# Second set of experts in two in-place passes within the network's block, and a new VectorE order in attention

## Chip, cores, metric

One NeuronCore of one Trainium2 chip (trn2) runs the whole program in one launch. The metric is the device time of an execution in microseconds; before the change the median of three executions is 2441.99 us (2441.07 to 2443.05).

## What is computed

The input is 4096 tokens of width 512, as (4, 1024, 512). Three stages act on the rows in turn, each behind a layer norm and with a residual:

```python
x = x + 0.5 * _L0_ffn_ref(_layernorm(x), gate_w, W, atoms, expert_atom_weights, importance, mask_idx)
x = x + _L0_attn_ref(_layernorm(x), norm1_w, wq, ..., w_gate, w_up, w_down)
x = x + 0.5 * _L0_ffn_ref(_layernorm(x), gate_w, W, atoms, expert_atom_weights, importance, mask_idx)
```

`_L0_ffn_ref` is a mixture of 8 experts: logits `xt @ gate_w.T`, the best two experts for each token, a softmax over the two, and for expert e a dense matrix of 512x512, which is `W` plus sparse values of its own; the two results are added with their weights. `_L0_attn_ref` is gated linear attention over chunks of 64 tokens (8 heads), then a network `silu(h2 @ w_gate) * (h2 @ w_up) @ w_down` of hidden width 1408. Matrix products of full precision are made of three passes over operands that are split in a high and a low part (`split_matmul`, L796).

## The kernel before

Each stage of the program is a `Phase` with its own buffers, semaphores and code for every engine; its end is a barrier of all engines and a clearing of its semaphores. The order on each engine is the order in which the code is written, and loops are unrolled by hand. The stages are `sparse_places`, `router` r1, `experts` e1, `attention`, `swiglu`, `experts` e2 and `combine` c2.

`attention` runs over 32 tiles of 128 tokens, software-pipelined: in one `step(i)` every engine works on parts of tiles i-2 to i+3 (the letters j = i-1, n = i+1, m = i+2). On VectorE (DVE) the step holds, in this order around the change: `x1` of tile m (the sum of the two experts' rows and x, L1355), `ls` of n (log sigmoid, L1360, waits for ScalarE's `lz`), `dp`, `sbd` and `state` of i (L1365, L1370, L1376), the mask (L1383), `ogT` (L1386), `gs` (L1390), then the statistics of `x1` (L1393 to L1398), `y`, `t1`, `t2` (L1401 to L1405), `h` (L1408, behind GpSimd's two powers at L1214 and L1216) and `x2` (L1413). On TensorE (PE) the projection to q and k writes the PSUM tile that `state` reads, so it waits for `state`; the transposes of `h` (L1439) wait for `h`.

`swiglu` holds the network's weights in SBUF (`arena`) and runs over 8 spans of 512 tokens with 11 chunks of the hidden width each: products for gate and up, Silu on ScalarE (L1756), product, split, product down. Beside span s the second router works on the rows of span s-1: layer norm (L1808 to L1824), transposes, logits, `choose` (the best two), `count` (a matmul that counts rows per expert) and `place`; GpSimd (POOL) then scatters each normed row to the buffer `dispatched`, in its two experts' regions (L1707, 8 indirect DMAs per span). Behind the last span the router's work on it stands alone, then SyncE (SP) writes 8 tiles of zeros behind the experts' rows (L1678), and a table of 72 blocks of 128 rows is computed (expert and first row of each). The softmax is taken once at the end (`ACT.Exp`, L1767), and `row_of` gives for each token where its two results will lie.

`experts` takes the 72 blocks: SP loads a block (L828), PE transposes it (L851), ScalarE (ACT) and DVE split it (L894, L887), PE multiplies by the expert's matrix, ACT copies the result out of PSUM (L899) and SP stores it to `routed` (L833). `combine` then gathers, for each of 32 tiles of tokens, two tiles of rows of `routed`:

```python
def gather(j, r, *_):
    pool.wait_ge(used, j + 1)
    pool.tensor_copy(idx[r][:].unsqueeze(2), row_of[:, :, bass.ds(j, 1)]).then_inc(idx_in, 1)
    pool.wait_ge(idx_in, j + 1)
    pool.sem_inc(ordered, 1)
    for k in range(2):
        pool.indirect_dma_start(y[r][k], None, routed, ...).then_inc(y_in[r], 16)
```

DVE adds each with its weight to the row of x (L995, L999), and SP stores the tile to the output (L970).

## Time and profile before

| | |
|---|---|
| median of 3 executions | 2441.99 us (2441.07 to 2443.05) |
| profiled execution, its own time | 2439.24 us |
| its span, first to last instruction | 2437.4 us |
| PE / DVE / ACT / POOL busy | 1981.9 / 1040.0 / 661.4 / 549.1 us |
| TensorE's mean granted clock | 0.913 of full speed |
| DMA | 308.20 MB, 126 GB/s over the span |

The profiled execution took 1.84 us more than its span (start and end around the instructions) and is 2.75 us below the median. Busy times are averages over stages that have different limits: from 300 to 500 us (e1), from 560 to 1215 us (attention), from 1247 to 2030 us (network with router), from 2080 to 2317 us (e2), and from 2320 us to the end (c2), where PE does nothing.

### The profile page before, as it was taken

The numbers are of one execution on the slowest core, as the hardware profiler recorded it, in microseconds if no ns is written. First come the engines' busy times: TensorE is split into PE (matmuls) and PEld (weight loads), VectorE is DVE, ScalarE is ACT, GpSimd is POOL, SyncE is SP. The second block draws the span as 40 slices with busy tenths as digits, with TensorE's granted clock in tenths as the row PEclk, the third lists the DMA queues.
The fourth block names the chain that finished last, engine by engine and source line by source line (L and its number), as shares of the span: only waits on it lengthen the run. The fifth ranks groups of instructions, "written<-read, shape, count | busy, mean of one in ns | idle before, by whom it ended". The sixth has DMA issues, their size and how long they took to land. (4 is left out here: it accounts for less than half of the span.)

```text
span 2437.4 us, 35287 instructions
## 1 busy us (share of the span) xinstructions
PE 1981.9 (81%) x10873; PEld 1576.2 (65%) x10874; DVE 1040.0 (43%) x2221; ACT 661.4 (27%) x1249; POOL 549.1 (23%) x650
## 2 busy tenths in 40 slices
PE   6523499948999999999869999999999994899900
PEld 4311388836777777777648877877877873678800
DVE  5538522225666666666534232322322324122234
ACT  1213333333333333333334111111111111233300
POOL 0664111112333333333200010110100102000065
PEclk9756699979999999999979999999999996899955
DMA  5466577751222222222143120211202155566476
GB/s 194 94 216 228 163 246 246 245 174 35 79 78 77 78 77 77 77 77 74 48 133 127 52 104 1 104 53 52 104 23 83 69 182 215 164 198 194 161 236 219
DMA packets 179114, 308.20 MB, mean 126 GB/s; under 512 B 24635, under 2 KB 69884, under 8 KB 178316
## 3 DMA queue, kind: packets, MB, share of 16 engines
q1 hardware_dynamic: 146900, 216.72, 27.1%
q0 software_dynamic: 32128, 90.33, 11.7%
q8 instruction: 54, 0.88, 0.2%
q14 instruction: 32, 0.26, 0.0%
HBM read 164.13 MB, written 142.87 MB: 126 GB/s over the span
## 5 line engine op out<-in xcount | busy, mean ns | idle before, releaser
L796 PE MATMUL ff_ps_g<-ff_hh,arena 128*128 128x512 f32 x1056 | 268.0, 402 | 16.3 <-DMA ff_hh<-h2T 10.3
L887 DVE TENSOR_TENSOR e_xT<-e_ps_T,e_xT 128x512 fp32r<-128x512 f32 x144 | 99.6, 692 | 378.7 <-ACT e_xT L894 378.7
L796 PE MATMUL ff_acc<-arena,ff_aT 128*128 128x512 f32 x1056 | 260.6, 396 | 0.0
L796 PE MATMUL ff_ps_u<-ff_hh,arena 128*128 128x512 f32 x1056 | 260.5, 395 | 0.0
L1870 DVE TENSOR_TENSOR ff_act<-ff_ps_u,ff_sg 128x512 f32<-128x512 f32 x88 | 60.9, 692 | 424.4 <-PE ff_ps_u L796 376.1
L796 PEld LDWEIGHTS ff_ps_g<-ff_hh,arena 128*128 128x128 f32 x1056 | 196.2, 190 | 64.7 <-issue 19.5
L796 PEld LDWEIGHTS ff_acc<-arena,ff_aT 128*128 128x128 f32 x1056 | 198.3, 188 | 48.0
L796 PEld LDWEIGHTS ff_ps_u<-ff_hh,arena 128*128 128x128 f32 x1056 | 197.9, 187 | 48.5
L796 PE MATMUL e_ps_y<-arena,e_xT 128*128 x864 | 217.2, 400 | 4.0 <-ACT e_yt L899 2.6
L796 PE MATMUL e_ps_y<-M,e_xT 128*128 x864 | 218.2, 402 | 1.2 <-DVE e_xT L887 0.5
L1707 POOL DMA_INDIRECT dispatched<-ff_bt,ff_sent x64 | 62.9, 982 | 530.4 <-DVE ff_sent L1859 491.3
L796 PEld LDWEIGHTS e_ps_y<-arena,e_xT 128*128 128x128 f32 x864 | 158.4, 189 | 36.8 <-issue 6.1
L796 PEld LDWEIGHTS e_ps_y<-M,e_xT 128*128 128x128 f32 x864 | 159.2, 190 | 33.8 <-issue 2.3
L899 ACT COPY e_yt<-e_ps_y 128x512 f32<-128x512 f32 x144 | 84.5, 587 | 312.8 <-PE e_ps_y L796 312.8
L1759 ACT CAST ff_aT<-ff_act 128x512 fp32r<-128x512 f32 x88 | 54.7, 621 | 277.0 <-DVE ff_act L1870 241.6
L1756 ACT ACTIVATE ff_sg<-ff_ps_g 128x512 f32<-128x512 f32 x88 | 52.7, 599 | 272.1 <-PE ff_ps_g L796 272.1
L796 PE MATMUL at_ps_qk<-at_w,at_hT 128*128 128x512 f32 x384 | 98.0, 404 | 23.8 <-DVE at_state L1376 23.8
L851 PEld LDWEIGHTS e_ps_T<-ident_r,e_xt 128*128 128x128 f32 x576 | 65.1, 141 | 70.2 <-DMA e_xt<-dispatched 50.8
L851 PE MATMUL e_ps_T<-ident_r,e_xt 128*128 128x128 f32 x576 | 66.8, 240 | 50.6 <-DMA e_xt<-dispatched 50.5
L796 PE MATMUL at_ps_four<-at_w,at_ogT 128*128 128x512 f32 x384 | 98.0, 405 | 3.5 <-DVE at_ogT L1386 3.5
L796 PE MATMUL at_ps_zg<-at_w,at_hT 128*128 128x512 f32 x384 | 100.3, 411 | 0.0
L796 PEld LDWEIGHTS at_ps_qk<-at_w,at_hT 128*128 128x128 f32 x384 | 69.8, 188 | 44.3 <-DVE at_state L1376 29.8
(344 smaller groups left out, 3031.4 us busy)
## 6 DMA issues: line engine op xcount, KB each, us to landing
e_xt<-dispatched SPq DMA_DIRECT2D x144, 256.0 KB, 2.7
routed<-e_yt SPq DMA_DIRECT2D x144, 256.0 KB, 2.3
m_store<-M POOLq DMA_DIRECT2D x64, 256.0 KB, 2.8
h2T<-at_h2T SPq DMA_DIRECT2D x32, 512.0 KB, 3.5
ff_hh<-h2T SPq DMA_DIRECT2D x8, 2048.0 KB, 10.1
arena<-m_store SPq DMA_DIRECT2D x8, 2048.0 KB, 8.1
table<-sp_zero SPq DMA_DIRECT2D x4, 2048.0 KB, 19.0
r_xn<-in_L_attn_x_dram SPq DMA_DIRECT2D x8, 1024.0 KB, 6.7
```

Of the source, the lines that this page charges most:

```text
L796: m = pe.matmul(out, lhs[a], rhs[b], start=first and n == 0, stop=last and n == 2)
L851: m = pe.transpose(ps_T[r % 2][:, kc, :].bitcast(F32R), xt[r][:, kc * P:(kc + 1) * P], cst["ident_r"][:])
L887: dve.tensor_tensor(xT[u][1][:], ps_T[u][:], xT[u][0][:].bitcast(F32), ALU.subtract).then_inc(low, 1)
L899: act.copy(yt[u][:], ps_y[u][:]).then_inc(y_ready, 1)
L1707: pool.indirect_dma_start(dispatched, bass.IndirectOffsetOnAxis(ap=sent[u][:, k, t:t + 1], axis=0), bt[u][:, t, :], None).then_inc(gone[u] ...
L1756: act.activation(sg[:], ps_g[:], ACT.Silu).then_inc(silu_s, 1)
L1759: act.copy(aT[b][0][:], act_f[:]).then_inc(high, 1)
L1870: dve.tensor_tensor(act_f[:], ps_u[:], sg[:], ALU.mult).then_inc(act_s, 1)
```

## The change

Three things change.

1. **Attention, DVE's order.** The statistics of `x1` come right behind `x1`, `ls` moves from ahead of `dp` to between `sbd` and `state`, and `gs` moves from behind `ogT` to behind `t2`. No instruction is added or removed.
2. **Router in the network's block.** First and second choices have regions of their own (2 x 8 instead of 8) in a buffer `slots`, whose rows are 514 numbers wide: each row carries its token's number and its weight. So the softmax is now taken in every span (ACT at f = 9, and five small DVE operations in `place`), the counts are over 16 regions, and the tile buffers are 516 wide. Blank rows (token number 4096, out of bounds) are stored once and copied from DRAM to DRAM behind the 16 regions. The last span's normed rows go to the other tile buffer, so its norm waits for old scatters and not for its own store to the output.
3. **Second experts in the same block, `combine` gone.** The network's rows are stored to the output itself. 78 blocks, 39 of first choices, then 39 of second ones, each: SP loads it (`load`), POOL reads its token numbers and gathers the rows of the output (`gather`, two blocks ahead), PE, ACT and DVE transpose, split and multiply as before, DVE adds the product from PSUM with its weight to the gathered rows (`add`), POOL scatters them back (`scatter`). Between the passes POOL waits until the scatters have landed. There are 6 buffers for each of rows, sums and products, no barrier between network and experts, and no `routed`, `held` or copy out of PSUM.

The core of the diff:

```diff
-                    if inside(n):
-                        wait(dve, S["lz"], n + 1)
-                        wait(dve, S["dec"], n - 1)
-                        dve.scalar_tensor_tensor(out=ls[nu], in0=zg, scalar=0.0, in1=lz,
-                                                 op0=ALU.min, op1=ALU.subtract).then_inc(S["ls"], 1)
+                    if inside(m):
+                        wait(dve, S["x1"], m + 1)
+                        dve.bn_stats(bn[u][:], x1[(r + 2) % 4][:]).then_inc(S["bn"], 1)
+                        wait(dve, S["bn"], m + 1)
+                        dve.sem_inc(S["bn_ok"], 1)
+                        dve.bn_aggr(mv[u][:], bn[u][:]).then_inc(S["mv"], 1)
+                        wait(dve, S["mv"], m + 1)
+                        dve.tensor_scalar(ve[u][:], mv[u][:, 1:2], LN_EPS, None, ALU.add).then_inc(S["ve"], 1)
...
+                    if inside(n):
+                        wait(dve, S["lz"], n + 1)
+                        wait(dve, S["dec"], n - 1)
+                        dve.scalar_tensor_tensor(out=ls[nu], in0=zg, scalar=0.0, in1=lz,
+                                                 op0=ALU.min, op1=ALU.subtract).then_inc(S["ls"], 1)
+                    if inside(i):
...
-                    if inside(n):
-                        wait(dve, S["sig"], n + 1)
-                        wait(dve, S["og"], n - 1)
-                        dve.tensor_tensor(gs[nu][:], ps_g, sig, ALU.mult).then_inc(S["gs"], 1)
-                    if inside(m):
-                        wait(dve, S["x1"], m + 1)
-                        dve.bn_stats(bn[u][:], x1[(r + 2) % 4][:]).then_inc(S["bn"], 1)
-                        wait(dve, S["bn"], m + 1)
-                        dve.sem_inc(S["bn_ok"], 1)
-                        dve.bn_aggr(mv[u][:], bn[u][:]).then_inc(S["mv"], 1)
-                        wait(dve, S["mv"], m + 1)
-                        dve.tensor_scalar(ve[u][:], mv[u][:, 1:2], LN_EPS, None, ALU.add).then_inc(S["ve"], 1)
...
+                    if inside(n):
+                        wait(dve, S["sig"], n + 1)
+                        wait(dve, S["og"], n - 1)
+                        dve.tensor_tensor(gs[nu][:], ps_g, sig, ALU.mult).then_inc(S["gs"], 1)
+                    if inside(m):
...
-                for e in range(E):
-                    row = sp.snap(sp.value_load(pad_i[0:1, e:e + 1], min_val=0, max_val=(E - 1) * REGION + TOK))
-                    sp.dma_start(dispatched[bass.ds(row, P), :], zrow[:]).then_inc(pads, 16)
+                sp.wait_ge(spare_s, 16)
+                for ke in range(2 * E):
+                    row = sp.snap(sp.value_load(pad_i[0:1, ke:ke + 1], min_val=0, max_val=(2 * E - 1) * REGION + TOK))
+                    sp.dma_start(slots[bass.ds(row, P), :], slots[SPARE:SPARE + P, :]).then_inc(pads, 16)
+                sp.wait_ge(gone[0], NSP // 2 * 2 * TS * 16)
+                sp.wait_ge(gone[1], (NSP // 2 - 1) * 2 * TS * 16)
+                sp.wait_ge(gone_last, 2 * TS * 16)
+                sp.wait_ge(pads, 32 * E)
+                sp.wait_ge(tab_s, 2)
+                sp.wait_ge(m_in, 16 * E)
+
+                def load(n, r, q, k):
+                    row = sp.snap(sp.value_load(tile_tab[0:1, 1, bass.ds(n, 1)] if not isinstance(n, int) else tile_tab[0:1, 1, n:n + 1],
...
+                    wait(sp, sent_out[r], q * 16)
+                    sp.dma_start(xt[r][:, 1 - k:1 - k + ROW].bitcast(F32), slots[bass.ds(row, P), :]).then_inc(xt_in[r], 16)
+                blocks_of(sp, load)
...
+                def gather(n, r, q, k):
+                    pool.wait_ge(xt_in[r], q * 16 + 16)
+                    wait(pool, sent_out[r], q * 16)
+                    pool.sem_inc(ordered, 1)
+                    pool.tensor_copy(idx[r][:], xt[r][:, D + 1:D + 2].bitcast(I32)).then_inc(idx_in, 1)
+                    pool.wait_ge(idx_in, n + 1)
+                    pool.sem_inc(ordered, 1)
+                    pool.indirect_dma_start(cur[r], None, out, bass.IndirectOffsetOnAxis(ap=idx[r][:], axis=0),
+                                            bounds_check=TOK - 1, oob_is_err=False).then_inc(cur_in[r], 16)
+
+                def scatter(n, r, q, k):
+                    pool.wait_ge(summed, n + 1)
+                    pool.sem_inc(ordered, 1)
+                    pool.indirect_dma_start(out, bass.IndirectOffsetOnAxis(ap=idx[r][:], axis=0), cur[r], None,
+                                            bounds_check=TOK - 1, oob_is_err=False).then_inc(sent_out[r], 16)
+
+                def step(n, r, q, k):
+                    m = n + LEAD
+                    if isinstance(n, int) and m >= HALF and n < HALF:
+                        pass
+                    elif not isinstance(n, int) or m < 2 * HALF:
+                        gather(m, (r + LEAD) % RING, q + (r + LEAD) // RING, k)
+                    scatter(n, r, q, k)
+                    if isinstance(n, int) and n == HALF - 1:
+                        for c in range(RING):
+                            pool.wait_ge(sent_out[c], 16 * ((HALF - 1 - c) // RING + 1))
+                        for m in range(HALF, HALF + LEAD):
+                            gather(m, m % RING, m // RING, 1)
+                for n in range(LEAD):
+                    gather(n, n, 0, 0)
+                blocks_of(pool, step)
+                for r in range(RING):
+                    pool.wait_ge(sent_out[r], 16 * (2 * HALF // RING))
...
+                    if f == 9:
+                        act.wait_ge(far_s, r + 1)
+                        act.activation(far[:], far[:], ACT.Exp).then_inc(end, 1)
...
-                    dve.wait_ge(x_out[u], (r // 2 + 1) * 16)
+                    if r < NSP - 1:
+                        dve.wait_ge(x_out[u], (r // 2 + 1) * 16)
+                    else:
+                        dve.wait_ge(gone[0], NSP // 2 * 2 * TS * 16)
+                    to = rows[u] if r < NSP - 1 else rows[0]
...
+                    dve.wait_ge(end, r + 1)
+                    st.chain(dve.tensor_scalar(w0[:], far[:], 1.0, None, ALU.add))
+                    st.chain(dve.reciprocal(w0[:], w0[:]))
+                    st.did(dve.tensor_scalar(label[:, :, D + 2], w0[:], 0.5, None, ALU.mult))
+                    st.chain(dve.scalar_tensor_tensor(out=label[:, :, 0], in0=w0[:], scalar=0.5, in1=far[:], op0=ALU.mult, op1=ALU.mult))
+                    st.chain(dve.tensor_copy(label[:, :, D + 1].bitcast(I32), token[:, r * TS:(r + 1) * TS]))
...
+                def add(n, r, q, k):
+                    m = n + 1
+                    if not isinstance(n, int) or m < 2 * HALF:
+                        take_x_low(m, (r + 1) % RING)
+                    dve.wait_ge(y_made, n + 1)
+                    dve.wait_ge(cur_in[r], q * 16 + 16)
+                    gate = xt[r][:, D + 2:D + 3] if k == 0 else xt[r][:, 0:1]
+                    dve.scalar_tensor_tensor(out=cur[r], in0=ps_y[r], scalar=gate.bitcast(F32), in1=cur[r],
+                                             op0=ALU.mult, op1=ALU.add).then_inc(summed, 1)
...
+                def turn_x(n, r, q):
+                    pe.wait_ge(xt_in[r], q * 16 + 16)
+                    wait(pe, x_low, n - 1)
+                    for kc in range(KC):
...
+                def expert(n, r, q, k):
+                    m = n + 1
+                    if not isinstance(n, int) or m < 2 * HALF:
+                        turn_x(m, (r + 1) % RING, q + (r + 1) // RING)
...
+                    pe.wait_ge(x_low, n + 1)
+                    wait(pe, summed, n - RING + 1)
+                    for kc in range(KC):
+                        op = split_matmul(pe, ps_y[r].unsqueeze(1), [xE[r % 2][h][:, kc, :] for h in range(2)],
```

How the change moves instructions is seen in three places. On VectorE in attention, one step of the steady loop, from `x1` on, before:

```order
L1355 SCALAR_TENSOR_TENSOR at_x_3<-at_yk_1,gate,at_s 128x512
L1360 SCALAR_TENSOR_TENSOR at_stage<-at_ps_zg,at_stage 128x768
L1365 SCALAR_TENSOR_TENSOR at_dp<-at_decay,at_keep 128x2
L1370 SCALAR_TENSOR_TENSOR at_sbd<-at_state,at_dp,at_vmask 128x256 x2
L1376 SCALAR_TENSOR_TENSOR at_state<-at_state,at_dp,at_ps_qk 128x64 x2
L1383 COPY_PREDICATED at_stage<-at_causal,at_ps_four 128x2x2x128 x2
L1386 TENSOR_TENSOR at_ogT<-at_ps_T,at_ogT 128x512
L1390 TENSOR_TENSOR at_gs<-at_ps_zg,at_stage 128x512
L1393 BN_STATS at_bn<-at_x_3 128x6
L1396 BN_AGGR at_mv<-at_bn 128x2
L1398 TENSOR_SCALAR at_ve<-at_mv 128x1
L1401 TENSOR_SCALAR at_y<-at_x_3,at_mv,at_rstd 128x512
```

and now:

```order
L1279 SCALAR_TENSOR_TENSOR at_x_3<-at_yk_1,gate,at_s 128x512
L1283 BN_STATS at_bn<-at_x_3 128x6
L1286 BN_AGGR at_mv<-at_bn 128x2
L1288 TENSOR_SCALAR at_ve<-at_mv 128x1
L1292 SCALAR_TENSOR_TENSOR at_dp<-at_decay,at_keep 128x2
L1297 SCALAR_TENSOR_TENSOR at_sbd<-at_state,at_dp,at_vmask 128x256 x2
L1303 SCALAR_TENSOR_TENSOR at_stage<-at_ps_zg,at_stage 128x768
L1309 SCALAR_TENSOR_TENSOR at_state<-at_state,at_dp,at_ps_qk 128x64 x2
L1316 COPY_PREDICATED at_stage<-at_causal,at_ps_four 128x2x2x128 x2
L1319 TENSOR_TENSOR at_ogT<-at_ps_T,at_ogT 128x512
L1322 TENSOR_SCALAR at_y<-at_x_3,at_mv,at_rstd 128x512
```

`ls` (L1360, now L1303, written into at_stage) has changed places with the statistics; `y` follows `ogT` directly.

On GpSimd in the loop that ends the program, one tile of `combine` before (the idx copy, then its two gathers):

```order
L951 UNCONDITIONAL_BRANCH
L951 ISA
L980 ISA
L980 COPY c_idx<-row_of 128x2
L984 DMA arena<-routed,c_idx 128x512 x2
L979 REGISTER_ALU
```

and one block of the experts' loop now:

```order
L1703 COPY ff_idx<-ff_hh 128x1
L1704 REGISTER_ALU
L1706 DMA ff_bt<-out_dram,ff_idx 128x512
L1710 REGISTER_ALU
L1712 DMA out_dram<-ff_bt,ff_idx 4096x512
```

A gather and a scatter have taken the place of two gathers, and they stand in a loop of 78 blocks instead of one of 32 tiles.

On ScalarE in the network, the span's tenth chunk (f = 9) and the one behind it, before:

```order
L1736 COPY ff_lT<-ff_ps_r 128x256
L1756 ACTIVATE ff_sg<-ff_ps_g 128x512
L1759 CAST ff_aT<-ff_act 128x512
L1756 ACTIVATE ff_sg<-ff_ps_g 128x512
L1759 CAST ff_aT<-ff_act 128x512
L1756 ACTIVATE ff_sg<-ff_ps_g 128x512
```

and now:

```order
L1783 CAST ff_aT<-ff_act 128x512
L1768 ACT_TABLE_LOAD
L1768 ACTIVATE ff_far<-ff_far 128x4
L1780 ACT_TABLE_LOAD
L1780 ACTIVATE ff_sg<-ff_ps_g 128x512
L1783 CAST ff_aT<-ff_act 128x512
```

Each of the seven spans that route rows holds two loads of function tables more, for Exp and back for Silu.

## Rows read from the trace of the kernel before

**Rows 1.** Stretches: us, busy PE, PEld, DVE, ACT, POOL, clock, DMA share, GB/s.

```profile
300.00:400.00 100.00, 99.76 (x504) 81.76 (x504) 21.46 (x31) 33.45 (x63) 16.73 (x31) 1.00 0.72 247
900.00:1000.00 100.00, 93.94 (x678) 75.94 (x677) 69.41 (x150) 38.12 (x78) 36.64 (x40) 1.00 0.25 75
1700.00:1800.00 100.00, 100.00 (x455) 79.74 (x453) 28.46 (x65) 17.14 (x29) 8.79 (x9) 1.00 0.18 64
2030.00:2080.40 50.40, 9.23 (x44) 6.08 (x44) 21.64 (x81) 4.60 (x8) 9.09 (x9) 0.52 0.52 191
2317.00:2437.40 120.40, 0.00 (x0) 0.00 (x0) 48.14 (x64) 0.10 (x1) 73.16 (x96) 0.52 0.71 229
```

**Rows 2.** Waits: who waited for whom, us in total, times, longest; PE in attention.

```profile
PE at_ps_qk L796 <- DVE at_state L1376: 23.8, 31, 0.9
PE at_ps_T L1439 <- DVE at_h L1408: 51.7, 32, 32.8
```

**Rows 3.** Timeline of one attention step: start, us, instruction [idle before <- releaser].

```profile
1018.81 0.75 DVE L1355 SCALAR_TENSOR_TENSOR at_x<-at_yk,gate,at_s 128x512 f32<-128x512 f32 x1 [0.16 <-DVE at_s L1351]
1020.58 0.85 ACT L1280 ACTIVATE at_stage<-at_stage 128x768 f32<-128x768 f32 x1
1021.45 0.96 DVE L1360 SCALAR_TENSOR_TENSOR at_stage<-at_ps_zg,at_stage 128x768 f32<-128x768 f32 x1 [1.89 <-ACT at_stage L1280]
...
1022.60 0.73 PE L1516 MATMUL at_ps_four<-at_qkT 32*128 32x128 f32 x16
1023.56 0.47 DVE L1376 SCALAR_TENSOR_TENSOR at_state<-at_state,at_dp,at_ps_qk 128x64 f32<-128x64 f32 x2
...
1024.09 3.07 PE L796 MATMUL at_ps_qk<-at_w,at_hT 128*128 128x512 f32 x12 [0.76 <-DVE at_state L1376]
...
1026.38 0.68 DVE L1393 BATCH_NORM_STATS2 at_bn<-at_x 128x6 f32<-128x512 f32 x1
...
1028.98 0.21 DVE L1405 TENSOR_SCALAR at_t<-at_t,at_rstd 128x1 f32<-128x1 f32 x1
1029.86 0.49 DVE L1408 TENSOR_SCALAR at_h<-at_y,at_r 128x512 f32<-128x512 f32 x1 [0.67 <-POOL at_r L1216]
...
1030.40 0.44 PE L1439 MATMUL at_ps_T<-ident,at_h 128*128 128x128 f32 x2 [0.44 <-DVE at_h L1408]
```

**Rows 4.** Timeline of the network, the chunk behind f = 9, and the table load at its end.

```profile
2019.45 2.96 PE L796 MATMUL ff_ps_u<-ff_hh,arena 128*128 128x512 f32 x12
2019.65 0.60 ACT L1756 ACTIVATE ff_sg<-ff_ps_g 128x512 f32<-128x512 f32 x1 [4.64 <-PE ff_ps_g L796]
...
2049.66 1.28 ACT L1767 ACT_TABLE_LOAD   x1
```

**Rows 5.** Timeline between the last span and the first block of e2.

```profile
2039.22 1.92 DVE L1824 TENSOR_SCALAR ff_bt<-ff_bt,ff_mv,ff_rstd 128x512 f32<-128x512 f32 x4 [3.63 <-DMA x<-ff_bt]
...
2057.53 10.33 SPq L1678 DMA_DIRECT2D dispatched<-ff_act  x8
...
2080.46 0.75 PE L851 MATMUL e_ps_T<-ident_r,e_xt 128*128 128x128 f32 x4 [25.71 <-DMA e_xt<-dispatched]
```

**Rows 6.** Timeline of e2: first block's product, first and last copy out of PSUM (72 copies).

```profile
2082.98 4.53 PE L796 MATMUL e_ps_y<-arena,e_xT 128*128 x12 [0.35 <-issue]
...
2087.62 0.59 ACT L899 COPY e_yt<-e_ps_y 128x512 f32<-128x512 f32 x1 [4.29 <-PE e_ps_y L796]
...
2316.52 0.59 ACT L899 COPY e_yt<-e_ps_y 128x512 f32<-128x512 f32 x1 [2.13 <-PE e_ps_y L796]
```

**Rows 7.** POOL in c2: group of gathers; copies (ns min/median/max); last gather's landing.

```profile
L984 POOL DMA_INDIRECT arena<-routed,c_idx x64 | 62.1, 971 | 35.8 <-POOL c_idx L980 26.0 <-issue 9.8
...
L980 POOL COPY c_idx<-row_of x32: 183/219/737, 2320.4 to 2426.3; 128x2 int32 x32
...
2428.56 3.77 DMA arena<-routed,c_idx
```

**Rows 8.** The same group for the gathers of attention.

```profile
L1208 POOL DMA_INDIRECT at_yk<-routed,at_idx x64 | 80.6, 1260 | 36.2 <-POOL at_idx L1204 26.4 <-issue 9.8
```

More of the change, by code:

```diff
@@ L1560, in swiglu @@
     CHUNK_F = 2 * 2 * KC * P + 2 * D
+    ROW, WIDE = D + 2, D + 4
+    SPARE = 2 * E * REGION
+    HALF = (TOK + E * (P - 1)) // P
+    RING = 6
+    LEAD = 2
+    assert 2 * HALF % RING == 0 and HALF % RING == RING // 2
     with Phase(nc, "ff", recycle=True) as ph:
@@ L1763, in _, with take_x @@
                             route(s - 1, f)
-                for f in range(3, 8):
+                for f in range(3, 10):
                     route(NSP - 1, f)
-                act.wait_ge(far_s, 1)
-                act.activation(far[:], far[:], ACT.Exp).then_inc(end, 1)
+                act.wait_ge(up_s, NSP * NF)
+                def take_x(n, r, q, k):
+                    act.wait_ge(x_turned, n + 1)
+                    wait(act, y_made, n - 1)
+                    act.copy(xE[r % 2][0], ps_X[r % 2]).then_inc(x_high, 1)
+                for n in range(RING):
+                    take_x(n, n, 0, 0)
+                with act.Fori(0, 2 * HALF // RING - 1) as q:
+                    for r in range(RING):
+                        take_x(q * RING + (RING + r), r, q + 1, 0)
             @block.vector
             def _(dve):
+                dve.memset(bt[1][:, TS - 1, :], 0.0).then_inc(blank, 1)
+                dve.wait_ge(blank, 1)
+                dve.memset(bt[1][:, TS - 1, D:D + 2].bitcast(I32), TOK).then_inc(blank, 1)
                 dve.wait_ge(nw_in, 16)
@@ L1918, in _ @@
-                for r in range(NSP):
-                    tiles = slice(r * TS, (r + 1) * TS)
-                    st.chain(dve.tensor_tensor(prod[:], chosen[:, :, tiles, :],
-                                               offset[:].unsqueeze(1).unsqueeze(1).broadcast_to([P, 2, TS, E]), ALU.mult))
-                    st.chain(dve.tensor_reduce(gate[:, :, tiles], prod[:], AX.X, ALU.add))
-                st.chain(dve.tensor_tensor(row_of[:], sent_f[:], gate[:], ALU.add))
-                dve.wait_ge(end, 1)
@@ L1925, in _ @@
-                st.chain(dve.tensor_scalar(w0[:], far[:], 1.0, None, ALU.add))
-                st.chain(dve.reciprocal(w0[:], w0[:]))
-                st.did(dve.tensor_scalar(gate[:, 0, :], w0[:], 0.5, None, ALU.mult))
-                st.chain(dve.tensor_tensor(far[:], w0[:], far[:], ALU.mult))
-                dve.tensor_scalar(gate[:, 1, :], far[:], 0.5, None, ALU.mult)
+                for k in range(2):
+                    half = slice(k * E, (k + 1) * E)
+                    st.chain(dve.tensor_tensor_scan(blocks_to[:, half], one_e[:, half], blocks[:, half], 0.0, ALU.mult, ALU.add))
@@ new lines, in _ @@
+                for k in range(2):
+                    some = slice(k * E, (k + 1) * E - 1)
+                    st.chain(dve.tensor_tensor(over[:, k], bc(blk[:, k], 1, E - 1), bc(blocks_to[:, some], 2, HALF), ALU.is_ge))
+                    st.chain(dve.tensor_reduce(te[:, k], over[:, k].rearrange("p e j -> p j e"), AX.X, ALU.add))
+                    st.chain(dve.tensor_tensor(over[:, k], over[:, k], bc(blocks[:, some], 2, HALF), ALU.mult))
+                    st.chain(dve.tensor_reduce(tb[:, k], over[:, k].rearrange("p e j -> p j e"), AX.X, ALU.add))
@@ L1931, in _ @@
+                take_x_low(0, 0)
+                blocks_of(dve, add)
             @block.tensor
```

280 lines of the change are left out of this document (132 added, 148 removed).

## Prediction

> **What bounds the kernel now.** I read the stretches first [rows 1], because 81% of busy TensorE is a mean over stages that differ. In the network (1700 to 1800 us) and in the first experts (300 to 400 us) PE is busy all the time at a granted clock of 1.00; nothing beside it can be gained there. In attention it is busy 93.9 of 100 us at clock 1.00. From 2030 to 2080 us, between network and second experts, it is busy 9 of 50 us, and from 2317 us to the end not at all: 120 us belong to GpSimd, busy 73 us of them with indirect DMAs and their index copies. So there are three places where time lies open: 6% of attention, the passage of 50 us, and `combine`.
>
> In attention the waits name two causes [rows 2]: PE waits 31 times for `state`, 23.8 us in all, and for `h` 51.7 us, of which 32.8 us is one wait at the start; 18.9 us remain for the steps. One steady step shows where they come from [rows 3]. PE ends its products for the mask at 1022.60 + 0.73 = 1023.33, `state` ends at 1024.03 and the next projection starts at 1024.09: 0.76 us lost. DVE had idled 1.89 us before that, from `x1` until ACT's `lz` (1020.58 + 0.85 = 1021.43). Later PE waits 0.44 us for `h`, which ends at 1030.35. Together 1.20 us a step.
>
> The last stage is a serial loop on POOL [rows 7]: an index copy, 0.81 us until the gather starts (26.0 us over 32), 0.97 us, 0.31 us, another gather of 0.97 us. From the first copy at 2320.4 to the last at 2426.3 it is 31 steps of 3.42 us.
>
> **The change, part by part.** (1) *Attention.* The statistics now fill the idle 1.89 us: 0.68 us for the first [rows 3] and two small operations of about 0.2 us like `t2`, with their waits some 1.35 us, so they end at about 1020.9. `dp` and `sbd` took 1.15 us between `ls` and `state`; they end at 1022.1. `ls` follows (0.96 us, its `lz` is there) until 1023.0, and `state` (0.47) until about 1023.45. PE is free at 1023.33, so of 0.76 us some 0.1 is left. `h` loses the statistics and `gs` from its path (`gs` now lies in the time of POOL's power), and comes over 2 us earlier; PE's 0.44 us goes whole. `ls` itself ends 0.6 us later than before, which delays the sigmoid and ACT's copy of `ogT`, but the product that needs it starts 3 us after `state`. What is late next is PE itself. Gain 1.1 us a step, 31 steps: **-34 us**. Bounds: 31 x 1.2 = -37; on the other side, if the later `ls` reaches the path, +0.6 a step, +19.
>
> (2) *Router inside the network.* Seven spans get ten small DVE operations' worth (1.2 us in `place`, wider counts) and two table loads. DVE is busy 28 of 100 us there [rows 1]. ACT waits 4.64 us before the Silu behind f = 9 [rows 4]; the load for Exp (1.28 us) and Exp fit in it. The load for Silu waits for the gate product, so Silu would end at 2019.65 + 1.28 + 0.60 = 2021.53, still before the up product ends at 2019.45 + 2.96 = 2022.41. Cover: that product; cost 0. By the Trainium skill, ScalarE: Activation LUTs, "What ACT_TABLE_LOAD costs", a switch of sets is 1.28 us and a drain of about as much, some 2.7 us in all. By it Silu would end 0.5 us behind the up product, against which PE's next need of the result, several products later, still stands. The trace agrees on 1.28 us; no row shows the drain. The counts over twice the columns are eight pairs of small matmuls: **+1 us**. A blank store at the start (one DMA) and other buffer pitches: 0, under DMA shares of 0.18.
>
> (3) *The passage.* The last norm no longer waits 3.63 us for the store of the rows [rows 5]. `place` has five small operations more, each like `t2` (0.21 us [rows 3]), and wider counts: 1.4 us. The 8 pads took 10.33 us on SP's queue, 1.29 each; 16 take 20.7, so +10.3. Between the last pad at 2067.9 and the first PE work at 2080.46 lie 12.6 us: two landings in a row (the pad's, the first load's; 3.8 us at most each by [rows 7]) stay, with 7.2 us for both, and 5.4 us of barrier and clearing go. -3.6 + 1.4 + 10.3 - 5.4 = **+2.7 us**. Bounds: -4 if SP's issue hides under landing, +20 if a copy from DRAM to DRAM costs twice a store, for which no row stands.
>
> (4) *The loop.* Before, from the first PE work of e2 (2080.46) to the end of the span: 356.9 us. Now one loop of 78 blocks. PE's own price of a block is (2316.52 - 2087.62)/71 = 3.22 us [rows 6]. POOL's is a copy, a wait, a gather, a scatter with its wait, the same pieces as a tile of `combine`: 3.42 us there [rows 7], and I take 3.40, so POOL sets the pace and PE stays busy 95%. The nearest rows bound it: 3.22 below (PE), and above 3.98, if an indirect DMA costs 1.26 us as in attention [rows 8] and not 0.97. DMA: three tiles of 256 KB in 3.40 us are 231 GB/s, as in `combine` (229) and below the 247 of the first experts [rows 1]. The rest: the first block's scatter ends about 9.2 us after PE's first work (7.1 us until the product is made at the low clock [rows 6], 0.75 for the add, 1.3 for the scatter). At the turn between the passes POOL waits for landing (3.77 us [rows 7] from issue), then issues two gathers that had been skipped ahead of it (2 x 2 us, already saved before), and the first of them has to land: about 4.6 us lost, bounds 0 and 9. The last scatter lands 2.8 us after its issue, and 0.9 us closes the block. 9.2 + 77 x 3.40 + 4.6 + 2.8 + 0.9 = 279.3 us against 356.9: **-78 us**; with the ends of the block's price -92 and -33.
>
> On the index copy a rule bears: a tile's copy took 0.18 to 0.74 us [rows 7], 0.22 in the median, and `combine`'s adds read two operands in SBUF. The Trainium skill, SBUF — State Buffer, "Who interferes with whom", says that a DVE instruction with two inputs in SBUF contends with a GpSimd instruction that reads SBUF, and one with a single such input does not. In the new loop both DVE operations read one operand from PSUM; by the rule all copies would be short, the block 3.3 us, and the sum 8 us lower.
>
> Sum: -34 + 1 + 2.7 - 77.6 = -108 us on the profiled execution's 2439.24 us, 2331. The median of the three runs stands 2.75 us above the profiled one, so **2334 us**.
>
> **Rivals.** *A dearer POOL.* Each indirect DMA at 1.26 us, and copies that wait: 77 x 0.58 = +45 us, 2379. For it: attention's and its busy DVE (69 us of 100); against it: `combine`'s 0.97 beside DVE at 48 of 120 us, which is nearer to the new loop (two operations of some 0.7 us in 3.4). *Attention keeps its waits*, or trades them for waits on `ogT` or POOL's powers: +34, 2368. For it: these waits move with every order; against it: DVE is idle for 30 of 100 us [rows 1], and the times above. *PE is the pace*: 3.22 us a block, -14, 2320; it needs POOL faster than in `combine`. *The switches show*: the Trainium skill, ScalarE: Activation LUTs, "Rules for kernel authors", advises to do all of one set before switching. As a mechanism here: if ACT's loads were on PE's path, 14 x 1.28 = +18 us, 2352; the cover of [rows 4] speaks against it. *Slower than before: PE at its low clock in the loop.* In [rows 1] the clock is 0.52 where PE idles, and the first block of e2 took 4.53 us for its product and 0.75 for its transposes [rows 5, 6], 5.28 us at 1.2 GHz. If waiting for POOL in each block kept it there, 77 blocks at 5.28 instead of 3.40 us and no turn to wait for are +140 us against my sum: 2474, slower. It decides from 3.40 + 108/77 = 4.8 us a block. Against it: at 94% busy in attention the level of 2.4 GHz was granted throughout. *The change does not do what it says*: if a scatter had to land before the next gather in every block, 3.8 us would be added to each; the waits in the code do that once only, so I give it nothing.
>
> **How the numbers follow.** The forecast as worked out (block 3.22 to 3.6 us, attention 25 us or more): 0.63. Dearer POOL 0.13, attention unchanged 0.10, both 0.05, switches 0.03, slower 0.05, the rest (0.01) about no change. The range reaches from 2312 (PE's pace, a shorter turn) to 2376, which takes in attention unchanged, the switches and half of the dearer POOL; left out are slower, both together, half of the dearer POOL, and a few per cent below. A difference of 0.2% (5 us) is about what a measurement of this kernel can tell from no change; faster 0.94, same 0.01, slower 0.05.
>
> **What would show it.** Attention steps of 19.3 us where they were 20.4, PE's waits for `state` and `h` near 0; Silu behind the second load ending before the up product; 16 pads in about 21 us, and the first transposes of the experts about 48 us behind the start of the last norm (41.2 before); scatters 3.4 us apart with POOL never idle for long, PE busy 95% at clock 1.00, one gap of 5 to 9 us at block 39. Blocks above 3.6 us, indirect DMAs above 1.1 us, or steps of attention above 20 us would make the forecast wrong.

## The result and the profile after

Before 2441.53 us (median of 4 runs, 2440.94 to 2443.05), after 2321.18 us (4 runs, 2320.28 to 2324.42): the ratio is 0.9509, 95% interval 0.9492 to 0.9525, a gain of 120 us. The profiled execution took 2320.28 us with a span of 2318.6 us, 118.8 us less than the span before. Cut at the same four events, the span tells where they came from:

| | before | after | difference | predicted |
|---|---|---|---|---|
| start to the network's first product | 1247.16 | 1196.30 | -50.9 | -34 |
| to the end of its last product | 780.9 | 783.0 | +2.1 | +1 |
| to the first transposes of the experts | 52.4 | 56.5 | +4.1 | +2.7 |
| to the end of the span | 356.9 | 282.8 | -74.1 | -77.6 |

The same stretches as in [rows 1], of the changed kernel (us, busy PE, PEld, DVE, ACT, POOL, clock, DMA share, GB/s), in attention, network, passage, both passes, and behind the last scatter:

```profile
640.00:740.00 100.00, 99.56 (x750) 81.28 (x749) 75.58 (x162) 41.76 (x84) 37.19 (x41) 1.00 0.28 83
1700.00:1800.00 100.00, 97.35 (x436) 77.23 (x436) 26.65 (x67) 19.27 (x31) 8.79 (x9) 0.98 0.17 59
1979.30:2035.80 56.50, 9.29 (x44) 6.10 (x45) 20.01 (x68) 4.57 (x8) 10.27 (x11) 0.53 0.66 226
2060.00:2160.00 100.00, 95.74 (x472) 76.39 (x471) 39.95 (x58) 17.00 (x29) 65.85 (x87) 1.00 0.69 206
2184.00:2284.00 100.00, 95.81 (x467) 76.19 (x467) 39.87 (x58) 17.01 (x29) 64.46 (x86) 1.00 0.70 205
2311.70:2318.60 6.90, 0.00 (x0) 0.00 (x0) 0.00 (x0) 0.00 (x0) 0.00 (x0) 0.65 0.01 0
```

Attention is full: PE is busy 99.6 of 100 us, where it was 93.9; in the loop PE is 96% busy at clock 1.00. PE's waits from 540 to 1250 us, against [rows 2]:

```profile
PE at_ps_T L1365 <- DVE at_h L1334: 34.2, 3, 32.5
PE at_ps_qk L796 <- DVE at_state L1309: 1.3, 6, 0.2
```

The wait for `h` is left at three places in the filling of the pipeline; the one for `state` is 0.2 us in every fourth step. Such a fourth step, against [rows 3]:

```profile
1017.80 0.75 DVE L1279 SCALAR_TENSOR_TENSOR at_x<-at_yk,gate,at_s 128x512 f32<-128x512 f32 x1 [0.16 <-DVE at_s L1275]
...
1019.65 0.15 DVE L1288 TENSOR_SCALAR at_ve<-at_mv 128x1 f32<-128x1 f32 x1
...
1020.88 0.95 DVE L1303 SCALAR_TENSOR_TENSOR at_stage<-at_ps_zg,at_stage 128x768 f32<-128x768 f32 x1
1021.33 0.73 PE L1442 MATMUL at_ps_four<-at_qkT 32*128 32x128 f32 x16
1021.75 0.46 DVE L1309 SCALAR_TENSOR_TENSOR at_state<-at_state,at_dp,at_ps_qk 128x64 f32<-128x64 f32 x2
...
1022.26 3.07 PE L796 MATMUL at_ps_qk<-at_w,at_hT 128*128 128x512 f32 x12 [0.21 <-DVE at_state L1309]
```

The statistics take 1.25 us behind `x1`, in the time in which DVE had idled for `lz`; `ls` follows with no idle time before it, and `state` ends at 1022.21, 0.15 us behind PE's products. The step is 18.99 us in the mean of 28 (18.92, each fourth 19.19), where it was 20.39.

The passage, against [rows 5], with SP's queue and PE's first transposes:

```profile
1988.01 1.92 DVE L1864 TENSOR_SCALAR ff_bt<-ff_bt,ff_mv,ff_rstd 128x512 f32<-128x512 f32 x4 [1.17 <-DMA slots<-ff_bt,ff_sent]
...
2007.28 22.00 SPq L1647 DMA_DIRECT2D slots<-slots  x16
...
2033.09 6.27 SPq L1659 DMA_DIRECT2D ff_hh<-slots  x6
2035.81 0.72 PE L2073 MATMUL ff_ps_g<-ident_r,ff_hh 128*128 128x128 f32 x4 [32.44 <-DMA ff_hh<-slots]
```

The norm waits 1.17 us for earlier scatters to land instead of 3.63 for the store. The 16 copies take 22.0 us, and the first transposes come 47.8 us behind the start of the norm (41.2 before).

One block on POOL, against [rows 7]: scatter, copy, gather, and the next scatter.

```profile
2113.19 1.02 POOL L1712 DMA_INDIRECT out_dram<-ff_bt,ff_idx  x1 [0.30 <-issue]
2114.20 0.21 POOL L1703 COPY ff_idx<-ff_hh 128x1 int32<-128x1 int32 x1
2115.29 1.05 POOL L1706 DMA_INDIRECT ff_act<-out_dram,ff_idx  x1 [0.88 <-POOL ff_idx L1703]
2116.64 1.02 POOL L1712 DMA_INDIRECT out_dram<-ff_bt,ff_idx  x1 [0.30 <-issue]
```

From scatter to scatter it is 3.45 us, and POOL hardly waits for a sum: what its rows name is the copy and issue, and of 78 scatters only the first and the last waited for DVE, 1.6 and 0.9 us. Meanwhile DVE's adds wait for the gathers that POOL issues late, 116.4 us before 52 of the 78. The turn between the passes, from the last scatter of the first pass to the first of the second:

```profile
2171.85 0.99 POOL L1712 DMA_INDIRECT out_dram<-ff_bt,ff_idx  x1 [0.50 <-issue]
...
2175.99 1.07 POOL L1706 DMA_INDIRECT ff_bt<-out_dram,ff_idx  x1 [0.91 <-POOL ff_idx L1703]
...
2179.48 0.75 DVE L1975 SCALAR_TENSOR_TENSOR ff_bt<-ff_acc,ff_hh,ff_bt 128x512 f32<-128x512 f32 x1 [7.64 <-DMA ff_bt<-out_dram,ff_idx]
2180.14 0.68 DVE L1966 TENSOR_TENSOR ff_hh<-ff_ps_u,ff_hh 128x512 fp32r<-128x512 f32 x1
...
2180.97 4.22 PE L796 MATMUL ff_ps_r<-arena,ff_hh 128*128 x11 [4.17 <-DVE ff_hh L1966]
2181.62 1.02 POOL L1712 DMA_INDIRECT out_dram<-ff_bt,ff_idx  x1 [0.30 <-issue]
```

DVE stands in the add that waits for the gather, and the low half of a later block's rows (L1966) is queued behind it; so PE waits too, 4.17 us, although it has six buffers for products. No run moved that operation, so this reading of the turn rests on the rows and on the order in the code.

### The profile page after: what moved, and what is told of

The parts are those of the page before. It is cut to its first block and busy times, and to the rows that moved or that the text cites. A ratio compares the mean times of both kernels' runs of the same rounds, so it can differ in the third digit from the quotient of the medians.

```text
span 2318.6 us, 35173 instructions
## 1 busy us (share of the span) xinstructions
PE 1997.0 (86%) x10969; PEld 1591.8 (69%) x10970; DVE 1055.3 (46%) x2262; ACT 648.1 (28%) x1204; POOL 638.4 (28%) x767
## 5 line engine op out<-in xcount | busy, mean ns | idle before, releaser
L1693 POOL DMA_INDIRECT slots<-ff_bt,ff_sent x64 | 62.1, 970 | 537.3 <-DVE ff_sent L1907 499.7
L796 PE MATMUL ff_acc<-arena,ff_hh 128*128 x624 | 159.3, 404 | 7.4 <-issue 5.3
L796 PEld LDWEIGHTS ff_acc<-arena,ff_hh 128*128 128x128 f32 x624 | 114.6, 189 | 34.2 <-issue 11.1
L887 DVE TENSOR_TENSOR e_xT<-e_ps_T,e_xT 128x512 fp32r<-128x512 f32 x72 | 49.8, 692 | 185.4 <-ACT e_xT L894 185.4
L796 PE MATMUL at_ps_four<-at_w,at_hT 128*128 128x512 f32 x384 | 97.7, 402 | 0.0
L1921 DVE TENSOR_TENSOR ff_aT<-ff_act,ff_aT 128x512 fp32r<-128x512 f32 x88 | 61.0, 693 | 75.3 <-ACT ff_aT L1783 75.3
L1132 POOL DMA_INDIRECT at_yk<-routed,at_idx x64 | 80.6, 1259 | 36.2 <-POOL at_idx L1128 26.4
L919 POOL DMA_DIRECT2D m_store<-M x64 | 34.6, 541 | 201.9 <-PE e_ps_y L796 201.9
```

Source lines behind the costliest of these rows:

```text
L796: m = pe.matmul(out, lhs[a], rhs[b], start=first and n == 0, stop=last and n == 2)
L887: dve.tensor_tensor(xT[u][1][:], ps_T[u][:], xT[u][0][:].bitcast(F32), ALU.subtract).then_inc(low, 1)
L919: pool.dma_start(store_v[:, bass.ds(n, 1), :], kept_v[:, bass.ds(n, 1), :]).then_inc(kept, 16)
L1132: pool.indirect_dma_start(yk[k][u][:], None, routed, bass.IndirectOffsetOnAxis(ap=idx[u][:, k:k + 1], axis=0)).then_inc(y_in[u], 16)
L1693: pool.indirect_dma_start(slots, bass.IndirectOffsetOnAxis(ap=sent[u][:, k, t:t + 1], axis=0), src[:, t, 1 - k:1 - k + ROW], None).then_in ...
L1921: dve.tensor_tensor(aT[b][1][:], act_f[:], aT[b][0][:].bitcast(F32), ALU.subtract).then_inc(low, 1)
```

## The experiments

**Attention: the order alone, and each of its three moves taken back.** The first kernel is the one before with the new order; the next three are the changed kernel with one operation put back.

```diff
 a1_order_alone: the kernel before, with
+  x1, [statistics], dp, sbd, [ls], state, mask, ogT, y, t1, t2, [gs], h
-  x1, [ls], dp, sbd, state, mask, ogT, [gs], [statistics], y, t1, t2, h
 a2_ls_back:     x1, statistics, [ls], dp, sbd, state, mask, ogT, y, t1, t2, gs, h
 a3_stats_back:  x1, dp, sbd, ls, state, mask, ogT, [statistics], y, t1, t2, gs, h
 a4_gs_back:     x1, statistics, dp, sbd, ls, state, mask, ogT, [gs], y, t1, t2, h
```

> The kernel before with the new VectorE order in attention and nothing else. Theory: the order alone gives all that attention gained, 1247.16 - 1196.30 = 50.9 us up to the network's first product: 28 steady steps of 18.99 instead of 20.39 us (39 us) and some 10 us in the first two steps, where PE no longer waits for h at a low clock. That is 2441.5 - 51 = 2390.5 us. Rival: the order gives only the waits of the steady steps, 1.1 us each (2407 us), and the rest comes from somewhere else in the change.

> The changed kernel with ls again ahead of dp, the statistics and gs in their new places. Theory: state is late because of ls alone, so PE's wait of 0.76 us for state comes back in 28 steps with 0.1 to 0.2 us of refilling behind it, and h stays free: steps of about 19.8 us, 2345 us. Rival: the statistics' move has already given state its room, and ls has no share: 2321 us.

> The changed kernel with the statistics again ahead of y, ls and gs in their new places. Theory: h was 0.44 us late with both the statistics (1.35 us) and gs (0.7 us) ahead of it; without gs it is in time, so PE waits for neither and the time stays at 2321 to 2324 us. Rival: the statistics lead to POOL's two powers, which are the long part of h's chain, so h comes 0.44 us late or more in each step: 2333 us or above.

> The changed kernel with gs again behind ogT, the statistics and ls in their new places. Theory: the early statistics alone give h over 1.35 us, more than the 0.44 us it lacked, so gs's place is worth nothing: 2321 us. Rival: gs (0.7 us) ahead of y delays h and what stands behind it on VectorE (x2 and the low halves), and PE waits again: 2333 us.

| | ratio to before (95%) | steady step, us | first transposes of og, us from the start | PE's waits for state, h in a steady step, us |
|---|---|---|---|---|
| before | 1 | 20.39 | 593.82 | 0.76, 0.44 |
| order alone | 0.9783 (0.9753, 0.9812) | 18.99 | 583.46 | 0.05, 0 |
| ls back | 0.9607 (0.9578, 0.9636) | 19.74 | 583.50 | 0.77, 0 |
| statistics back | 0.9572 (0.9542, 0.9601) | 19.37 | 588.62 | 0, 0.25 |
| gs back | 0.9519 (0.9490, 0.9548) | 18.99 | 586.39 | 0.05, 0 |
| all new (after) | 0.9509 (0.9492, 0.9525) | 18.99 | 583.99 | 0.05, 0 |

The order alone gives 2441.5 x 0.0217 = 53 us (46 to 60, and attention's part in the table above is 51): the theory of this run holds, not the 34 us of the prediction. `ls` alone carries the wait for `state`, and it costs 0.0098 x 2441.5 = 24 us, as expected. Of the third, my theory fell: with the statistics back, PE waits for `h` again. The rows of that step show what comes between:

```profile
1019.23 0.57 POOL L1138 TENSOR_TENSOR at_rstd<-at_ve,at_power 128x1 f32<-128x1 f32 x1 [6.25 <-DVE at_ve L1319]
1019.83 0.55 DVE L1322 TENSOR_SCALAR at_y<-at_x,at_mv,at_rstd 128x512 f32<-128x512 f32 x1 [0.69 <-POOL at_rstd L1138]
...
1020.83 0.54 POOL L1140 TENSOR_TENSOR at_r<-at_t,at_power 128x1 f32<-128x1 f32 x1 [1.04 <-DVE at_t L1326]
1021.41 0.49 DVE L1334 TENSOR_SCALAR at_h<-at_y,at_r 128x512 f32<-128x512 f32 x1
```

`gs` did leave the chain to `h`, but it had stood ahead of the statistics, and moved behind `t2` it fills the time of POOL's second power; the first power's 0.69 us of DVE's waiting stays. With the statistics early that wait is gone too. PE's side counts as well. Counted from the end of PE's products for the mask, `h` is made 5.99 us later, where before it took 7.02 (1023.33 to 1030.35), so it did gain 1.03 us. But PE, freed of its wait for `state`, is ready for `h` after 5.78 us instead of 6.63. Of the 0.44 us that `h` was late, some 0.25 are left. `gs`'s own place can't be told from zero in the ratios; its trace has the same steps, and starts `og`'s transposes 2.4 us later, which is also the distance of the medians (2323.61 and 2321.18 us).

The start of the pipeline (the column of `og`'s transposes) shows what I had not priced. In the first steps PE had waited 3.31 and 2.66 us for `h`. The first products behind the first of these waits, in the kernel before and then in the changed one:

```profile
560.88 1.12 PE L1439 MATMUL at_ps_T<-ident,at_h 128*128 128x128 f32 x4 [3.31 <-DVE at_h L1408]
...
564.44 4.36 PE L796 MATMUL at_ps_zg<-at_w,at_hT 128*128 128x512 f32 x12
```

```profile
558.04 0.66 PE L1365 MATMUL at_ps_T<-ident,at_h 128*128 128x128 f32 x4 [1.17 <-DVE at_h L1334]
...
560.67 3.06 PE L796 MATMUL at_ps_zg<-at_w,at_hT 128*128 128x512 f32 x12
```

A transpose group of 1.12 us against 0.66, a projection of 4.36 against 3.06: behind the longer wait PE ran part of this stretch at 1.2 GHz, behind the shorter one at 2.4 (granted clock 0.87 and 1.00 from 560 to 600 us). Shorter waits and faster products together bring the first transposes of `og` 9.8 us forward.

**The loop: what sets POOL's pace.** In the first, both indirect DMAs take the numbers from the rows themselves. In the second and fourth, POOL has one and two more powers of 128 x 4 numbers per gather, whose results are not used. In the third the copy is made one block earlier.

```diff
 b1_direct_index
-  pool.tensor_copy(idx[r][:], xt[r][:, D + 1:D + 2].bitcast(I32)).then_inc(idx_in, 1)
-  pool.wait_ge(idx_in, n + 1)
+  IndirectOffsetOnAxis(ap=xt[r][:, D + 1:D + 2].bitcast(I32), axis=0)
 b2_pool_slower, d4_pool_slowest: between pool.wait_ge(idx_in, n + 1) and the gather
+  pool.tensor_tensor(rstd[:], ve[:], power[:], ALU.pow)
 (d4 only)
+  pool.tensor_tensor(near[:], ve[:], power[:], ALU.pow)
 d1_copy_earlier: in a step, copy of block n + 3 between the gather of n + 2 and the scatter of n
+  prepare(m + 1, ...)      # waits for the rows, copies; the wait on idx_in stays ahead of the gather
```

> The changed kernel whose gathers and scatters in the loop take the token numbers from the loaded rows themselves (128 numbers that lie far apart) instead of from a copy; POOL's index copy and the wait of 0.88 us behind it are gone. Theory (POOL sets the pace): its block falls from 3.48 us to gather 1.05, 0.3, scatter 1.02 and 0.3, some 2.7 us, PE's 3.16 us become the pace, and the pass from first choices to second ones (2.2 us lost now) hides behind the blocks that PE is ahead: 72 x 0.32 + 2 = 25 us less, 2296 us, PE busy 98% or more. Rival 1: PE sets the pace already: 2321 us. Rival 2: numbers that lie apart make an indirect DMA dearer (1.4 us or more, to be read from the rows), and the pace stays near 3.4: 2315 us or above.

> The changed kernel with one more small power on POOL (1.04 us in the trace) in each block's gather; its result is not used. Theory (POOL sets the pace, and PE keeps its clock): 78 x 1.05 to 1.1 us more, 2403 to 2407 us, blocks of 4.55 us, PE busy 66% of the loop at a granted clock of 1.00. Rival A (the mechanism of the slower rival): PE that waits a third of each block falls to its low clock, and a block takes PE 5.28 us: 2460 us. Rival B (POOL is not the pace): less than 40 us more.

> The changed kernel with POOL's index copy made one block earlier, so that the wait for it is long fulfilled when the gather comes; the copy itself stays. Theory: of the 0.88 us between copy and gather only 0.19 are the copy's completion (with a power put in between, the power started after 0.19 us and the gather 0.20 us behind it); the other 0.7 us are the sequencer's own work for the gather, which the wait keeps from running beside the copy. So POOL's block falls to gather 1.05, copy 0.2, scatter 1.02 and gaps, some 2.9 us, PE is the pace, and the time is that of the kernel without the copy, 2303 us. Rival: a gather behind a copy costs those 0.88 us wherever the wait stands, or the copy's own time counts: blocks of 3.4 us, 2318 us.

> The changed kernel with two more small powers on POOL in each block's gather; their results are not used. One power made the block 4.06 us. Theory: the second has nothing left to hide behind and adds 1.04 us and a gap: blocks of 5.15 us, 2367 + 78 x 1.09 = 2452 us, slower than the kernel before; PE stays at a granted clock of 1.00 in most stretches, busy 62%. Rival (the mechanism of the slower rival): at this share of waiting PE is granted its low clock, its own block is 5.28 us, and the loop follows it: 2462 us or above, with a clock of 0.5 to 0.6 in the loop's stretches.

| | median us | ratio (95%) | steady block, us | first to last scatter, us |
|---|---|---|---|---|
| after | 2321.18 | 0.9509 (0.9492, 0.9525) | 3.45 | 266.7 |
| direct index | 2303.33 | 0.9431 (0.9408, 0.9455) | 3.16 | 248.7 |
| copy earlier | 2303.89 | 0.9443 (0.9424, 0.9463) | 3.16 in the mean | 247.7 |
| one power more | 2366.89 | 0.9690 (0.9666, 0.9713) | 4.06 | 312.1 |
| two powers more | 2440.53 | 1.000 (0.9991, 1.001) | 5.04 | 383.6 |

POOL sets the pace: work added to it lengthens the block, work taken from it shortens the block down to PE's 3.16 us and no further. There PE is busy all the time (direct index, columns as above):

```profile
2060.00:2160.00 100.00, 100.00 (x507) 81.41 (x506) 45.49 (x64) 18.49 (x32) 64.40 (x64) 1.00 0.72 224
```

How much POOL can spare shows where POOL catches up behind a pause, in the kernel with the direct index:

```profile
2229.48 1.01 POOL L1709 DMA_INDIRECT out_dram<-ff_bt,ff_hh  x1 [0.30 <-issue]
2230.80 1.02 POOL L1703 DMA_INDIRECT ff_act<-out_dram,ff_hh  x1 [0.31 <-issue]
2232.12 1.02 POOL L1709 DMA_INDIRECT out_dram<-ff_bt,ff_hh  x1 [0.30 <-issue]
```

That is 2.64 us a block; numbers that lie 2064 bytes apart do not make the DMA dearer. The first rival and the second fall. The gain is 18 us, not 25: I had the turn hidden behind PE's lead, but it costs 5.5 us (the five intervals between adds from block 38 on are 21.3 us, where 5 x 3.16 = 15.8). By the rows of the turn above DVE's queue holds PE there, so PE can't use its six buffers, and with PE as the pace such a stop is not made good.

One power more cost 0.61 us a block, not 1.05. Its rows:

```profile
2100.24 0.21 POOL L1703 COPY ff_idx<-ff_hh 128x1 int32<-128x1 int32 x1
2100.64 1.04 POOL L1706 TENSOR_TENSOR ff_rstd<-ff_ve,ff_power 128x4 f32<-128x4 f32 x1 [0.19 <-POOL ff_idx L1703]
2101.88 1.10 POOL L1707 DMA_INDIRECT ff_sg<-out_dram,ff_idx  x1 [0.20 <-issue]
```

From the copy's end to the power 0.19 us, from the power to the gather 0.20; without the power the gather had started 0.88 us behind the copy. So of the 0.88 us only 0.19 are the wait for the copy, and some 0.7 us can run beside work of POOL, but not beside a wait. The kernel with the copy a block earlier confirms it: it keeps all 78 copies, and POOL's quickest blocks take 2.72 us, 0.08 more than without copies. With PE as the pace the time is that of the kernel without them. What the 0.7 us consist of no row tells; the trace has no instruction of POOL's there.

With two powers the block is 5.04 us, and the kernel is as fast as the one before (ratio 1.000). Expected were 5.15 and 2452 us; the second power added 0.98 us a block, not 1.09. Its clock, in two of the stretches (columns as above):

```profile
2240.00:2280.00 40.00, 28.68 (x119) 22.54 (x120) 10.79 (x16) 4.10 (x7) 34.68 (x41) 0.83 0.38 119
2280.00:2320.00 40.00, 27.89 (x127) 21.99 (x126) 10.78 (x16) 4.68 (x8) 34.55 (x41) 0.96 0.47 144
```

PE, busy 70 to 72% of the time, is granted 0.83 to 0.96 of full speed in these stretches: it is at 1.2 GHz for a part of the time only, and its work still fits in POOL's block. The low clock came, but never set the pace.

**The passage: blank rows.** The first kernel splits the 16 copies between SP's queue and ACT's, the second reads them also from a tile in SBUF, the third (direct index, one queue) holds back those of the second choices. The fourth joins the first with the direct index.

```diff
 b3_pads_two_queues
-  for ke in range(2 * E):      # on SP
+  for ke in range(E):          # on SP
+  for ke in range(E, 2 * E):   # on ACT, ahead of its part in the loop
 d2_pads_from_sbuf: both, and
-  dma_start(slots[bass.ds(row, P), :], slots[SPARE:SPARE + P, :])
+  dma_start(slots[bass.ds(row, P), :], blank_rows)
 e1_late_pads: b1_direct_index, and on SP
+  pad(0); ...; loads of blocks 0 to 5; pad(1); ...; ahead of block 39: sp.wait_ge(pads, 32 * E)
```

> The changed kernel with the 16 copies of blank rows split: 8 on SP's queue, 8 on ACT's. Theory: the passage is set by their issue, 1.375 us each, so it gets 8 x 1.375 = 11 us shorter; the last scatter lands at about 2020.2 us and the last copy at about 2022.1, so the copies still end last: 2310 us. Rival: the copies share what they wait for (the 16 DMA engines), each takes twice as long, and nothing is gained: 2321 us.

> The changed kernel with the copies of blank rows on two queues and read from a tile in SBUF, not from DRAM. On two queues from DRAM to DRAM they were issued in 11.6 us, but landed 9.6 us behind their issue (3.8 us before), and 3 us were gained. Theory: what they waited for is the copies' reading of DRAM, so from SBUF they land within 4 us again and the whole 11 us come: 2311 us. Rival: the DMA engines are the limit for 6.3 MB of blank and scattered rows whatever they read: 2318 us.

> The changed kernel with both: token numbers taken from the loaded rows, and the copies of blank rows on two queues. Theory: the two gains lie in different stretches and add up: 2321 - 25 - 11 = 2285 us. Rival: an earlier start of the loop meets scatters or stores that are still landing, and under 30 us remain of the 36.

> The kernel of the direct index (2303 us), whose copies of blank rows behind the regions of the second choices (8 of 16) are issued only behind the loads of the first six blocks, and are waited for only ahead of block 39. Theory: half the bytes and half the issues leave the passage, so the first load starts 11 us earlier (8 x 1.375), and the 2 MB moved into the loop hide beside the first blocks, where SP and the DMA engines have room (share 0.7): 2303 - 11 = 2292 us. Rival: in the loop the copies delay the gathers and the next loads by some us, and what was gained in the passage is given back: 2298 us or above.

Two queues: 2318.50 us, ratio 0.9492 (0.9469, 0.9516); from SBUF: 2318.01 us, 0.9495 (0.9479, 0.9511); with the direct index: 2300.80 us, 0.9420 (0.9396, 0.9444), the sum of 18 and 3 us: the two gains add up, as its theory had it, but each was smaller than expected. The issue was halved in each, and nearly nothing came of it. How the copies and scatters land (KB each, median us from issue to landing) in the changed kernel, from 2007 to 2030 us:

```profile
slots<-slots SPq DMA_DIRECT2D x16, 257.0 KB, 3.8
slots<-ff_bt,ff_sent POOLq DMA_INDIRECT x8, 6.4
```

The same with two queues:

```profile
slots<-slots SPq DMA_DIRECT2D x8, 257.0 KB, 9.6
slots<-slots ACTq DMA_DIRECT2D x8, 257.0 KB, 9.2
slots<-ff_bt,ff_sent POOLq DMA_INDIRECT x8, 10.1
```

And there the timeline of the two queues, copies and first loads:

```profile
2007.71 11.57 SPq L1647 DMA_DIRECT2D slots<-slots  x8
2007.74 11.27 ACTq L1795 DMA_DIRECT2D slots<-slots  x8
...
2030.42 21.90 SPq L1659 DMA_DIRECT2D ff_hh<-slots  x9
```

Issued in half the time, the copies landed 9.6 us after their issue instead of 3.8, the scatters after 10.1 instead of 6.4: 16 copies and 8 scatters of 0.26 MB are 6.3 MB between 2007 and 2030 us, 275 GB/s. The mean busy share of the DMA engines was 1.03 from 2015 to 2020 us and 0.98 from there to 2025 (in the changed kernel 1.01 and 0.85). So right behind the limit of the queue stood that of the DMA engines, 3 us away. From SBUF they landed hardly sooner (7.9 and 9.1 us), so reading DRAM was not it. Fewer copies in the passage help, which takes bytes and issues away together: with half of them moved behind the first loads (2295.75 us, ratio 0.9395, 0.9381 to 0.9410), the first transposes come 47.8 us behind the end of the last product, not 56.9 as with the direct index alone. Of these 9.1 us 5.7 are left in the span and 7.6 in the medians; the first scatter comes 1.2 us later behind them, and the passes are 2.4 us longer, 251.1 against 248.7 us from first to last scatter, where 8 copies (10.45 us of SP's queue) lie beside the first blocks. The median lies between theory (2292) and rival (2298). It is the fastest kernel of this study, 1.1% below the change itself. Copies of the last two columns only, a few bytes a row, were not tried.

## Why the prediction was right, and where it was not

The predicted 2334 us were 13 us above the 2321; the sum erred by 17 us in one term and by 1 to 4 us, the other way, in the three others. Another 2 us is the distance from the profiled execution to the median, 2.75 taken and 0.9 measured. So the total is nearer than its largest term because errors cancelled.

*Attention, -34, measured -51.* The mechanism held in each part: statistics in the idle time (1.35 us worked out, 1.25 measured), 0.1 us left of the wait for `state`, none for `h`. The term that was mis-sized was "1.1 us a step, 31 steps". A step gained 1.40 us, more than all the waits that the rows named (1.20), and the start gained 9.8 us, which no term held: I had put aside the long waits of the first steps (32.8 us of them is one wait that stays) and counted them like steady ones, while these two were 3.3 and 2.7 us long and cost the clock as well. Even my bound of -37 was too small. The experiments show where the 0.2 us over the waits arise, though not why. A step without any wait is 18.92 us; with `ls` back it is 19.74, 0.82 more for a wait of 0.77, and with the statistics back 19.37, 0.45 more for a wait of 0.25. Each wait costs more than it is named with, 0.05 and 0.20 us, and the step before with both was 1.47 us above 18.92 for waits of 1.20: the same 0.25 to 0.27. "What is late next is PE itself" is what the stretch shows, with PE busy 99.6 of 100 us.

*Router in the network, +1, measured +2.1.* The cover was right, its working not quite. The rows of ACT behind f = 9:

```profile
1375.50 1.28 ACT L1768 ACT_TABLE_LOAD   x1
1376.79 0.20 ACT L1768 ACTIVATE ff_far<-ff_far 128x4 f32<-128x4 f32 x1
1377.01 1.28 ACT L1780 ACT_TABLE_LOAD   x1
1380.12 0.60 ACT L1780 ACTIVATE ff_sg<-ff_ps_g 128x512 f32<-128x512 f32 x1 [1.82 <-PE ff_ps_g L796]
```

I had the load for Silu wait for the gate product, and Silu 1.28 us later for it. The load does not wait: it runs 0.02 us behind Exp, beside the product, and Silu starts with the product's end. Both loads are free. The Trainium skill, ScalarE: Activation LUTs, "What ACT_TABLE_LOAD costs", adds a drain of about the same length to each switch; here Exp starts 0.01 us behind its load and the next load 0.02 us behind Exp, so no drain shows. The term's price, the counts, was wrong: their matmuls take 0.2 us more over the seven spans (5.0 us against 4.8), and 1.85 of the 2.1 us lie in one place. At the same gate product about halfway through the network, behind its third matmul, PE stops in both kernels, 2.33 us before (until 1633.82 us) and 2.89 now (until 1583.44), and the nine matmuls left of it take 3.73 us where they took 2.26. PE's rows name nobody that it waited for, so the cause of this stop stays open, and that the term came out near its forecast is luck.

*The passage, +2.7, measured +4.1.* The norm came 2.5 us earlier, not 3.6, for it now waits 1.17 us for the scatters of the span before, which I had given nothing. The copies cost +11.7 instead of +10.3 (1.375 us each, not 1.29), `place` +1.0 instead of +1.4, and the two landings take 6.5 us instead of 7.2. The "about 48 us" from the norm to the first transposes were 47.8. What the step did not see is that the queue was only 3 us ahead of the DMA engines.

*The loop, -78, measured -74.* The first scatter ends 9.25 us behind PE's first work (9.2 predicted). From there to the last scatter 266.7 us, where 77 x 3.40 + 4.6 gave 266.4: the block is 3.45, as the indirect DMAs take 1.05 and 1.02 us instead of 0.97; the turn lost 2.2 us, inside its bounds; two pauses cost 2.4, and the last two blocks, which gather nothing, gave back 3.7. So errors of 6 us one way and 6 the other cancelled. The end was mis-sized: 6.9 us behind the last scatter, not 3.7. For the copies the rule of the Trainium skill, SBUF — State Buffer, "Who interferes with whom", agrees with the rows: with one operand of every add in PSUM, all 78 took 0.18 to 0.23 us, where `combine` had some of 0.74 [rows 7]. But the block of 3.3 us that I drew from it did not come, since the DMAs were dearer.

*The rivals.* A dearer POOL came by a tenth of its price: 0.05 to 0.08 us for each DMA, not 0.29. "PE is the pace" was refuted here and became true with the direct index. Attention did not keep its waits, but each of the two it had would have stayed with one move less: 24 us hang on `ls`, 16 on the statistics (0.38 us a step and 4.6 us at the start). The slower rival was a fair warning of where the change stops paying: "from 4.8 us a block", and at 5.04 us it measured 1.000. But its mechanism, PE's clock, was not what makes a block long.

## What to carry to other kernels

Price the filling of a pipeline by its own waits, not by those of its steady steps: they can be several times as long and take the clock with them. Look for what an in-order engine prepares behind a wait: a copy of 0.2 us with a wait on it cost 0.8 us here, and made one block earlier it cost 0.08 us of POOL's time and nothing in all. And before a queue's issue is split, compare its bytes with what the DMA engines moved at their best in the same stretch; the next limit may stand 3 us behind.
